# The first of three transformer stages: from two rounds of four groups to one loop with three groups in flight

## Chip, cores and metric

One Trainium2 chip, one of its cores. The metric is the device time of one execution in microseconds (us). The kernel before takes 1017.9 us, the median of 3 runs (1016.67 to 1022.94).

## What is computed

`x` holds 64 sequences of 64 rows with 128 features, 4096 rows, and `ctx` a context of the same shape. Four blocks follow each other, each with a residual; all of the work is fp32 but for the quantised products at the end.

```
def first_block(tgt, memory):              # tgt = layernorm(x)
    q, k, v = tgt @ Wq.T + bq, tgt @ Wk.T + bk, tgt @ Wv.T + bv
    sa = softmax(q k^T / sqrt(128)) @ v @ out_proj_w.T + out_proj_b
    x = ln(tgt + sa, g1, be1)
    q1, k2, v2 = x @ wq.T + bq, memory @ wk.T + bk, memory @ wv.T + bv
    x = ln(x + softmax(q1 k2^T / sqrt(128)) @ v2, g2, be2)
    return ln(x + relu(x @ w1.T + b1) @ w2.T + b2, g3, be3)
x = x + first_block(layernorm(x), ctx)
x = x + moe_block(layernorm(x))            # causal attention over 16 heads, router, 2 of 8 experts
x = x + cross_attention(layernorm(x), ctx) # 16 heads
x = x + bitlinear_ffn(layernorm(x))        # ternary weights, 8 bit rows, 512 hidden
```

Attention goes over the 64 rows of one sequence (in the second block over the batch).

## The kernel before, in words

The rows are cut into 32 tiles of 128 and 8 groups (`NG`) of four tiles, 512 rows. There are three stages. A (lines 300 to 956) is the first block; B the second with its experts; C the third and fourth. Between them the rows go through DRAM. A handover to the next stage waits for all groups.

Each engine has its own program: TensorE (PE) multiplies and transposes into eight PSUM banks, ScalarE (ACT) copies out of PSUM with bias, relu or exp, VectorE (DVE) does reductions and two-operand work, GpSimd (POOL) the roots of the variances and some additions, and SyncE (SP) issues the loads and stores. Every handover is a semaphore; each engine works its program strictly in the written order, so that order is the schedule.

Stage A before: two rounds of `NS` = 4 groups. Group s owns banks 2s and 2s+1 and 13 buffers of 512 columns. The helper `skewed` writes out a phase: each of its stages runs one group behind the stage ahead of it.

```
skewed(rows_T, context_T, queries, keys, scores(0))
skewed(values, keys2, values2)
skewed(probs_T(0), attend(0), project, stream_T(0))
skewed(normed_T(0), queries2, scores(1))
skewed(probs_T(1), attend(1), stream_T(1))
skewed(normed_T(1), up, down, stream_T(2))
```

Those are PE's six phases (lines 1492 to 1497); the other engines have phases to match. A phase ends before the next begins on that engine, and a round before the next round. Per group: the rows' statistics (`dve_stats`, lines 844 to 859: four bn_stats and seven small operations), root and shift on POOL (`pool_rstd`, lines 398 to 403), normalisation of four tiles on ACT (`act_apply`, line 609), transposes of rows and context, q and k with features on partitions (512 columns each), scores by tile. Softmax: DVE takes maximum and difference on the two 64 by 64 diagonal blocks (lines 920, 924), ACT the exp in SBUF (line 664), DVE the row sum (line 931) and reciprocal, POOL the product (line 466); then PE turns the probabilities and ACT copies them. The attended product gives features by rows, transposed; so do the output projection (`project`, 512 columns) and `down`. Each of the three residuals is added in that form (line 940) and turned back by four transposes (`stream_T`) so that bn_stats can read rows. The last phase multiplies by g3 and adds x and be3 (lines 947, 949; the sum of x and be3 is POOL's, line 471), and SP stores the rows.

Copies out of PSUM in stage A have one line, 656 (with a bias, or plain); relu is line 670. All matrix products have line 1305; transposes have 1391 in stage A and 1379 in the others.

Stage C (PE from line 1673, ACT from 756, DVE from 1224, POOL from 551) is already one loop of passes: pass f attends group f, quantises group f−1 and finishes group f−2, and prepares f+1. It loads and turns the context again for every group (`c_context_T`, `c_context`): the turn stands behind the copy of the turned rows, and the query product waits for the context's copy.

## Time and profile before

| what | us |
|---|---|
| median of 3 runs | 1017.9 |
| profiled execution | 1021.77 |
| its span, first to last instruction | 1020.0 |
| busy in the span: PE 754.7, DVE 608.4, ACT 511.2, POOL 377.6 | |
| stage A, to the end of its last row addition | 254.3 |
| stages B and C, from there | 765.7 |

The busy times are sums over instructions. A matmul's end is modelled, since matmuls are pipelined: a busy PE is not one at its peak. The granted clock of PE is given as a share of 2.4 GHz; it has two levels, 1.2 and 2.4 GHz, shown as 0.50 and 1.00, and means between them.

### The profile page before, as it was taken

Reading aid. Unit: us, or ns where it says so; the run is one execution under the profiler, and the core shown is the slowest. Engines: PE = TensorE matmul, PEld = TensorE weight load, DVE = VectorE, ACT = ScalarE, POOL = GpSimd, SP = SyncE. Lnnn points to the kernel's source line nnn. Section 1 sums busy time; section 2 is a strip of 40 time slices with the busy share of each in tenths; the row PEclk is TensorE's granted clock in tenths of the full one; section 3 lists DMA queues with packets and bytes.
Section 4 is the critical chain, followed back from the end, with each engine's and each line's share of the span. In section 5 each row is a group of like instructions: output and inputs, shape, how many; then the busy total and the mean of one; then the engine's idle time right before and its main releaser. Section 6 shows DMA issues by size and latency. Waiting matters only on the chain.

```text
span 1020.0 us, 14949 instructions
## 1 busy us (share of the span) xinstructions
PE 754.7 (74%) x5226; PEld 543.4 (53%) x5234; DVE 608.4 (60%) x1782; ACT 511.2 (50%) x990; POOL 377.6 (37%) x472
## 2 busy tenths in 40 slices
PE   3977968886499888998218999408987887878733
PEld 2755456633277666776216777303665565556532
DVE  5464335525358888778444554402478778876864
ACT  4766376563356666655111212104366767686554
POOL 6124112412212555444547665387154332110100
PEclk9998979788589999889658999755899999997975
DMA  9200010001400111001113333412010010000000
GB/s 289 64 1 1 10 32 1 1 1 31 93 1 11 33 33 32 23 27 30 50 42 80 87 95 85 132 39 52 11 32 22 24 40 1 22 22 9 3 11 21
DMA packets 37561, 40.69 MB, mean 40 GB/s; under 512 B 5424, under 2 KB 29040, under 8 KB 37360
## 3 DMA queue, kind: packets, MB, share of 16 engines
q1 hardware_dynamic: 31088, 26.34, 9.2%
q0 software_dynamic: 6400, 13.40, 5.0%
q8 instruction: 44, 0.72, 0.3%
q14 instruction: 29, 0.24, 0.1%
HBM read 24.35 MB, written 15.37 MB: 39 GB/s over the span
## 4 chain that ended last, share of the span: by engine, by line
PE 48%; DVE 23%; ACT 13%; issue 6%; POOL 6%; DMA 2%; SPq 1%; another core or an unknown queue 0%; DVEq 0%; ACTq 0%; POOLq 0%
PE banks L1305 38%; PE banks L1351 3%; DVE mx L865 3%; ACT arena L622 3%; POOL arena L577 2%; ACT arena L609 2%; PE banks L1379 2%; PE banks L1391 2%; DVE am L1199 2%; DVE arena L867 1%; PE banks L1625 1%; POOL xs_scratch L511 1%; PE banks L1608 1%; DVE arena L878 1%; ACT arena L787 1%
## 5 line engine op out<-in xcount | busy, mean ns | idle before, releaser
L1305 PE MATMUL banks<-arena 128*128 128x128 f32 (+1 forms) x2304 | 248.0, 350 | 11.2 <-DVE arena L878 5.6
L1305 PEld LDWEIGHTS banks<-arena 128*128 128x128 f32 (+1 forms) x2304 | 195.9, 176 | 61.8 <-issue 35.7
L1305 PE MATMUL banks<-arena,w_t 128*128 128x512 f32 x272 | 141.8, 643 | 17.7 <-ACT arena L765 12.4
L865 DVE TENSOR_REDUCE mx<-banks 128x16 f32<-128x1024 f32 x64 | 78.1, 1220 | 35.5 <-PE banks L1305 34.8
L635 ACT ACTIVATE arena<-banks 128x512 f32<-128x512 f32 x128 | 68.3, 598 | 54.5 <-PE banks L1351 54.5
L1305 PE MATMUL banks<-e_w,arena 128*128 x432 | 79.2, 321 | 3.8 <-DVE arena L1120 0.9
L1379 PE MATMUL banks<-ident,arena 128*128 128x128 f32 x192 | 34.9, 311 | 62.9 <-ACT arena L609 45.1
L548 POOL DMA_INDIRECT arena<-xs_scratch,row_i x72 | 68.0, 944 | 35.0 <-DVE arena L1114 18.5
L1305 PEld LDWEIGHTS banks<-arena,w_t 128*128 128x128 f32 x272 | 48.9, 205 | 59.5 <-issue 27.3
L867 DVE TENSOR_TENSOR arena<-banks,mx 128x1024 f32<-128x1024 f32 x64 | 78.4, 1225 | 2.2
L1351 PE MATMUL banks<-ident,arena 128*128 128x128 f32 x512 | 72.2, 292 | 8.5 <-DVE arena L867 8.4
L1391 PE MATMUL banks<-ident,arena 128*128 128x128 f32 x256 | 46.5, 319 | 43.0 <-ACT arena L609 26.8
L511 POOL DMA_INDIRECT xs_scratch<-arena,slot_i x64 | 62.3, 974 | 38.5 <-issue 20.2
L1305 PE MATMUL banks<-w_t,arena 128*128 128x128 f32 x384 | 57.7, 301 | 25.3 <-ACT arena L639 15.8
L577 POOL DMA_INDIRECT arena<-y_scratch,yp_i x64 | 60.9, 952 | 38.1 <-DMA y_scratch<-arena 19.4
L1305 PEld LDWEIGHTS banks<-w_t,arena 128*128 128x128 f32 x384 | 53.0, 211 | 37.5 <-ACT arena L629 15.1
L1305 PEld LDWEIGHTS banks<-e_w,arena 128*128 128x128 f32 x432 | 60.8, 194 | 18.6 <-issue 16.3
L1351 PEld LDWEIGHTS banks<-ident,arena 128*128 128x128 f32 x512 | 62.2, 151 | 12.0 <-DVE arena L867 11.5
L1391 PEld LDWEIGHTS banks<-ident,arena 128*128 128x128 f32 x256 | 35.0, 163 | 62.2 <-issue 22.0
L940 DVE SCALAR_TENSOR_TENSOR arena<-banks,cols,arena 128x512 f32<-128x512 f32 x24 | 18.0, 748 | 79.2 <-PE banks L1305 79.2
L401 POOL TENSOR_TENSOR small_a<-small_a,minus_half 128x4 f32<-128x4 f32 x24 | 25.7, 1069 | 104.3 <-DVE small_a L859 104.3
L1379 PEld LDWEIGHTS banks<-ident,arena 128*128 128x128 f32 x192 | 24.3, 159 | 72.2 <-issue 53.3
(228 smaller groups left out, 1319.9 us busy)
## 6 DMA issues: line engine op xcount, KB each, us to landing
y_scratch<-arena SPq DMA_DIRECT2D x36, 128.0 KB, 2.3
x_scratch<-arena SPq DMA_DIRECT2D x8, 256.0 KB, 2.3
x_scratch<-arena SPq DMA_DIRECT2D x16, 128.0 KB, 2.3
arena<-in_ctx SPq DMA_DIRECT2D x8, 256.0 KB
out<-arena SPq DMA_DIRECT2D x8, 256.0 KB, 2.4
x_all<-x_scratch SPq DMA_DIRECT2D x2, 896.0 KB, 9.0
arena<-xs_scratch,row_i POOLq DMA_INDIRECT x72, 2.6
e_w<-in_L_ffn_w SPq DMA_DIRECT2D x1, 1024.0 KB, 7.9
```

Of the source, the lines that this page charges most:

```text
L401: gp.tensor_tensor(out=at[4], in0=at[3], in1=minus_half[:, :], op=ALU.pow).then_inc(L["rs"], 1)
L511: gp.indirect_dma_start(out=xs_dram, out_offset=bass.IndirectOffsetOnAxis(ap=slot_i[:, k, t:t + 1], axis=0), in_=xg[:, k, t, :].bitcast(I3 ...
L548: gp.indirect_dma_start(out=gx[:, n % GBUF, t, :].bitcast(I32), out_offset=None, in_=xs_dram, in_offset=bass.IndirectOffsetOnAxis(ap=row_i ...
L577: gp.indirect_dma_start(out=yg[:, f % 2, k, t, :], out_offset=None, in_=y_dram, in_offset=bass.IndirectOffsetOnAxis(ap=yp_i[:, tile:tile + ...
L622: act.activation(km_T[:, j, :], banks[:, bank, :], ACT.Identity, bias=b_keys_m[:, ph, j:j + 1], scale=head_mask[:, j:j + 1]).then_inc(H["k ...
L635: act.activation(pr_T[:, k % 2, g, :, :, :], banks[:, 2 * (k % 2) + g, :].rearrange("p (r u k) -> p r u k", r=2, u=2), ACT.Exp).then_inc(H ...
L865: dve.reduce_max(of_unit(mx, k), unit_scores(k), X).then_inc(H["sub"], 1)
L867: dve.tensor_tensor(out=unit_probs(k), in0=unit_scores(k), in1=of_unit(mx, k).unsqueeze(2).to_broadcast([P, 16, SEQ]), op=ALU.subtract).th ...
L1305: return pe.matmul(dst, lhsT, rhs, start=start, stop=stop, skip_group_check=True)
L1351: last = pe.transpose(bank_tiles(2 * c + g)[:, 2 * pair + u, :], pr[:, c, g, pair, 2 * u:2 * u + 2, :].rearrange("p j k -> p (j k)"), iden ...
L1379: last = pe.transpose(bank_tiles(bank)[:, t, :], tiles[:, t, :], ident[:, :])
L1391: last = pe.transpose(bank_tiles(2 * s + bank)[:, t, :], tiles[:, t, :], ident[:, :])
```

## The change

- Stage A becomes one loop of NG + 3 = 11 passes. In pass p each engine works on group a = p (first attention), b = p − 1 (second attention), c = p − 2 (up, relu, down) and d = p − 3 (third normalisation and result). The buffers are no more one set per group but one or two per purpose; banks too: 0 for rows, q and values, 1 for b's products, 2 and 3 for scores and turned probabilities of the two attentions, 4 and 5 for the attended product of both, 6 and 7 for context, up and down.
- The output projection is folded into the values: once, ahead of the loop, PE multiplies the value weights with the projection's; the product's bias goes into a row. `project` and its copy vanish.
- The attended product has the probabilities as its stationary operand and gives rows; the values have a 129th column of ones, which gives the sum of the probabilities. Probabilities are turned as differences, and ACT takes the exp as it copies them out of PSUM. DVE multiplies by the reciprocal of the sum and adds the residual in one operation per tile. The down product gives rows in the same way: 16 products of 128 columns for 4 of 512. The three `stream_T` go.
- Residuals are needed as rows as well as transposed: POOL computes them with wide operations (g times the normalised rows, plus be), six of 128 x 512 a pass. The row table grows from 9 to 16 rows.
- The turned context of each group stays in SBUF (`kv_all`, 8 groups); stage C uses it and no longer loads, turns and copies the context.
- At the start x comes in parts of 2 and 6 groups instead of 4 and 4, the second behind the weights; the context in parts of one group, in two buffers. `ident` is made first on POOL, the other constants after the first two roots.

```diff
--- before.py
+++ after.py
...
+    for p in range(NG + 3):
+        if p + 2 < NG:
+            sp.wait_ge(A["ctx_T"], p + 1)
+            context_in(p + 2)
+        if p >= 3:
+            x1_out(p - 3)
+    for par in range(2):
+        sp.wait_ge(A[f"out{par}"], 16 * NG // 2)
...
-    c_context_in(0)
     sp.wait_ge(R["moved"], 1)
...
+PASSES = NG + 3
+STATS_3_1_2 = ((3, 3), (1, 0), (2, 1))
+APPLY_2_3_1 = ((2, 2), (3, 3), (1, 0))
+BOTH = ((1, 0), (2, 1))
+WIDE = (("r1", 1), ("r1b", 1), ("r2", 2), ("r2b", 2), ("bias", 0), ("start", 3))
...
+def attended_rows(t):
+    return banks[:, 4 + t // 2, (t % 2) * (D + 1):(t % 2) * (D + 1) + D]
...
+    def norm_a(place, n):
+        at = a_small(place)
+        before = nth(STATS_3_1_2, place, n)
+        pool_rstd(gp, LA, before, at)
+    def wide(out, a, row, op):
+        gp.tensor_tensor(out=out[:, :, :], in0=a, in1=row.to_broadcast([P, GT, D]), op=op).then_inc(A["wide"], 1)
+    def a_pass(p):
+        a, b, c, d = p, p - 1, p - 2, p - 3
+        if 0 <= b < NG:
+            gp.wait_ge(LA["ap"], (nth(APPLY_2_3_1, 1, b) + 1) * GT)
+            if b >= 1:
+                gp.wait_ge(A["y"], (nth(BOTH, 2, b - 1) + 1) * GT)
+            wide(a_r1, a_xh1[:, :, :], ROW_G1, ALU.mult)
+            gp.wait_ge(A["wide"], nth(WIDE, "r1", b) + 1)
+            wide(a_r1, a_r1[:, :, :], ROW_BE1, ALU.add)
+        if 0 <= d < NG:
+            norm_a(3, d)
+        if 0 <= c < NG:
+            gp.wait_ge(LA["ap"], (nth(APPLY_2_3_1, 2, c) + 1) * GT)
+            if c >= 1:
+                gp.wait_ge(A["y3"], c)
+            wide(a_r2, a_xh2[:, :, :], ROW_G2, ALU.mult)
+            gp.wait_ge(A["wide"], nth(WIDE, "r2", c) + 1)
+            wide(a_r2, a_r2[:, :, :], ROW_BE2, ALU.add)
+        if a < NG:
+            gp.wait_ge(L0["ap"], (a + 1) * GT)
+            if a >= 1:
+                gp.wait_ge(A["y"], (nth(BOTH, 1, a - 1) + 1) * GT)
+            wide(a_xb, a_xn[:, a % 2, :, :], ROW_AO, ALU.add)
+        if 0 <= d < NG:
+            if d >= 2:
+                gp.wait_ge(A[f"out{d % 2}"], (d // 2) * 16)
+            wide(a_x1[:, d % 2, :, :], x_all[:, d * GT:d * GT + GT, :], row_vec[:, 1:2, :], ALU.add)
+        if a + 2 < NG:
+            pool_rstd(gp, L0, a + 2, small_first(a + 2))
+        if a < NG:
+            norm_a(1, a)
+        if 0 <= b < NG:
+            norm_a(2, b)
...
+    def exp(k, n):
+        act.wait_ge(A["p_T"], nth(BOTH, k, n) + 1)
+        for r in range(2):
+            rows = slice(SEQ * r, SEQ * r + SEQ)
+            act.activation(a_pt[rows, k - 1, :, rows], bank_tiles(1 + k)[rows, :, rows], ACT.Exp, scale=SINGLE_SCALE).then_inc(A["p_out"], 1)
...
+    def a_pass(p):
+        a, b, c, d = p, p - 1, p - 2, p - 3
+        if a < NG:
+            take(a_q[:, :], banks[:, 0, :], "q", a + 1, "qk_out", bias=col("a_q"))
+            take(a_k[:, :], banks[:, 2, :], "k", a + 1, "qk_out", bias=col("a_k"))
+        if 0 <= c < NG:
+            apply(2, c, lambda t: a_y2[:, t, :], a_xh2)
+        if 0 <= b < NG:
+            take(a_res1[:, :], banks[:, 1, :], "n1_T", b + 1, "res1", bias=col("be1"), scale=col("g1"))
+        if a < NG:
+            take(a_v[:, :, 0:D], bank_tiles(0), "v", a + 1, "v_out", func=ACT.Copy)
+        if 0 <= c < NG:
+            take(a_res2[:, :], banks[:, 6, :], "n2_T", c + 1, "res2", bias=col("be2"), scale=col("g2"))
+        if 0 <= b < NG:
+            take(a_q1[:, :], banks[:, 1, :], "q1", b + 1, "q1_out", bias=col("c_q"))
+        if 0 <= c < NG:
+            hidden(c, 0, 1)
+        if a < NG:
+            exp(1, a)
+            take(a_k2[:, a % 2, :], banks[:, 1, :], "k2", a + 1, "k2_out", bias=col("c_k"))
+        if 0 <= c < NG:
+            hidden(c, 2)
+        if 0 <= b < NG:
+            exp(2, b)
+        if a + 1 < NG:
+            apply_first(a + 1)
+        if a < NG:
+            take(a_v2[:, a % 2, :, 0:D], bank_tiles(0), "v2", a + 1, "v2_out", func=ACT.Copy)
+        if 0 <= c < NG:
+            hidden(c, 3)
+        if 0 <= d < NG:
+            apply(3, d, lambda t: a_y3[:, t, :], a_xh3)
+        if a + 1 < NG:
+            source(a + 1)
+        if a < NG:
+            apply(1, a, lambda t: a_y1[:, t, :], a_xh1)
...
-    def c_context(f):
-        act.wait_ge(C["ctx_T"], f + 1)
-        act.activation(kv_T[:, :], banks[:, 5, :], ACT.Copy).then_inc(C["kv"], 1)
...
             c_round_h(f - 2, 1)
-        if nxt:
-            c_context(f + 1)
...
+    def a_attended(k, n, rows, y):
+        at = nth(BOTH, k, n)
+        dve.wait_ge(A["pv"], at + 1)
+        over = rc_a[:, k - 1, :]
+        link(dve.reciprocal(over.rearrange("p (b u) -> p b u", b=2), banks[:, 4:6, 0:2 * (D + 1)].rearrange("p b (u c) -> p b u c", c=D + 1)[:, :, :, D:D + 1].rearrange("p b u a -> p b (u a)")), A["xg"], nth(BOTH, k, n) + 1)
+        for t in range(GT):
+            dve.scalar_tensor_tensor(out=y[:, t, :], in0=attended_rows(t), scalar=over[:, t:t + 1], in1=rows[:, t, :], op0=ALU.mult, op1=ALU.add).then_inc(A["y"], 1)
+        dve.wait_ge(A["y"], (at + 1) * GT)
+    def a_pass(p):
+        a, b, c, d = p, p - 1, p - 2, p - 3
+        if 0 <= d < NG:
+            dve.wait_ge(A["dn"], d + 1)
+            dve.wait_ge(A["wide"], nth(WIDE, "r2b", d) + 1)
+            link(dve.tensor_tensor(out=a_y3[:, :, :], in0=bank_tiles(7), in1=a_r2[:, :, :], op=ALU.add), A["y3"], d + 1)
+            a_stats(3, d, a_y3)
+        if a < NG:
+            a_shift(1, a)
+        if 0 <= b < NG:
+            a_shift(2, b)
+        if 0 <= d < NG:
+            dve.wait_ge(LA["ap"], (nth(APPLY_2_3_1, 3, d) + 1) * GT)
+            dve.tensor_tensor(out=a_xh3[:, :, :], in0=a_xh3[:, :, :], in1=row_vec[:, 0:1, :].to_broadcast([P, GT, D]), op=ALU.mult).then_inc(A["x3"], 1)
+            dve.wait_ge(A["x3"], d + 1)
+            dve.wait_ge(A["wide"], nth(WIDE, "start", d) + 1)
+            dve.tensor_tensor(out=a_x1[:, d % 2, :, :], in0=a_xh3[:, :, :], in1=a_x1[:, d % 2, :, :], op=ALU.add).then_inc(A["out"], 1)
+        if a + 2 < NG:
+            first_stats(a + 2)
+        if a < NG:
+            dve.wait_ge(A["wide"], nth(WIDE, "bias", a) + 1)
+            a_attended(1, a, a_xb, a_y1)
+            a_stats(1, a, a_y1)
+        if 0 <= b < NG:
+            dve.wait_ge(A["wide"], nth(WIDE, "r1b", b) + 1)
+            a_attended(2, b, a_r1, a_y2)
+            a_stats(2, b, a_y2)
...
+    def scores(k, n):
+        if k == 1:
+            pe.wait_ge(A["qk_out"], 2 * n + 2)
+            to_rows(2, a_q, lambda t: a_k[:, t * P:(t + 1) * P]).then_inc(A["s"], 1)
+        else:
+            pe.wait_ge(A["q1_out"], n + 1)
+            if n >= 1:
+                pe.wait_ge(A["p_out"], (nth(BOTH, 2, n - 1) + 1) * 2)
+            to_rows(3, a_q1, lambda t: a_k2[:, n % 2, t * P:(t + 1) * P]).then_inc(A["s"], 1)
...
+    def attend(k, n, values):
+        at = nth(BOTH, k, n)
+        pe.wait_ge(A["p_out"], (at + 1) * 2)
+        if at >= 1:
+            pe.wait_ge(A["y"], at * GT)
+        for t in range(GT):
+            last = mm(pe, banks[:, 4 + t // 2, (t % 2) * (D + 1):(t % 2 + 1) * (D + 1)], a_pt[:, k - 1, t, :], values[:, t, :])
+        last.then_inc(A["pv"], 1)
+    def down(c, *tiles):
+        pe.wait_ge(A["h"], (c + 1) * FB)
+        for t in tiles:
+            for f in range(FB):
+                last = mm(pe, bank_tiles(7)[:, t, :], a_h[:, f, t * P:(t + 1) * P], w_t[:, BLOCKS.index(("f2", f)), :], start=f == 0, stop=f == FB - 1)
+        if GT - 1 in tiles:
+            last.then_inc(A["dn"], 1)
+    def a_pass(p):
+        a, b, c = p, p - 1, p - 2
+        nxt = a + 1 < NG
+        if a < NG:
+            pe.wait_ge(A["src"], a + 1)
+            mm(pe, banks[:, 0, :], weight("a_q"), a_src[:, :]).then_inc(A["q"], 1)
+            if a >= 1:
+                pe.wait_ge(A["p_out"], (nth(BOTH, 1, a - 1) + 1) * 2)
+            mm(pe, banks[:, 2, :], weight("a_k"), a_src[:, :]).then_inc(A["k"], 1)
+        if 0 <= b < NG:
+            pe.wait_ge(LA["ap"], (nth(APPLY_2_3_1, 1, b) + 1) * GT)
+            pe.wait_ge(A["k2_out"], b + 1)
+            pe_tiles(pe, 1, a_xh1).then_inc(A["n1_T"], 1)
+        if a < NG:
+            pe.wait_ge(A["qk_out"], 2 * a + 1)
+            if a == 0:
+                pe.wait_ge(W["fused"], 7)
+            to_rows(0, a_src, lambda t: w_vo[:, :]).then_inc(A["v"], 1)
+        if 0 <= c < NG:
+            pe.wait_ge(LA["ap"], (nth(APPLY_2_3_1, 2, c) + 1) * GT)
+            pe.wait_ge(A["kv"], min(c + 3, NG))
+            pe_tiles(pe, 6, a_xh2).then_inc(A["n2_T"], 1)
+        if 0 <= b < NG:
+            pe.wait_ge(A["res1"], b + 1)
+            mm(pe, banks[:, 1, :], weight("c_q"), a_res1[:, :]).then_inc(A["q1"], 1)
+        if a < NG:
+            scores(1, a)
+        if 0 <= c < NG:
+            pe.wait_ge(A["res2"], c + 1)
+            if c >= 1:
+                pe.wait_ge(A["y3"], c)
+            up(c, 0)
+        if 0 <= b < NG:
+            scores(2, b)
+        if 0 <= c < NG:
+            up(c, 1)
+        if a < NG:
+            probs_T(1, a)
+            if b >= 0:
+                pe.wait_ge(A["q1_out"], b + 1)
+            mm(pe, banks[:, 1, :], weight("c_k"), kv_all[:, a, :]).then_inc(A["k2"], 1)
+        if 0 <= c < NG:
+            up(c, 2)
+        if 0 <= b < NG:
+            probs_T(2, b)
+        if a < NG:
+            pe.wait_ge(A["v_out"], a + 1)
+            to_rows(0, kv_all[:, a, :], lambda t: weight("c_v")).then_inc(A["v2"], 1)
+            attend(1, a, a_v)
+        if 0 <= c < NG:
+            up(c, 3)
+            down(c, 0, 1)
+        if 0 <= b < NG:
+            pe.wait_ge(A["v2_out"], b + 1)
+            attend(2, b, a_v2[:, b % 2, :, :])
+        if nxt:
+            rows_T(a + 1)
+            if c >= 0:
+                pe.wait_ge(A["h"], (c + 1) * FB)
+            context_T(a + 1)
+        if 0 <= c < NG:
+            down(c, 2, 3)
...
+    pe.transpose(banks[:, 7, 0:P], weight("a_v"), ident[:, :]).then_inc(W["turned"], 1)
+    pe.wait_ge(W["turned"], 2)
+    mm(pe, banks[:, 7, P:2 * P], w_turned[:, :], weight("a_o"))
+    mm(pe, banks[:, 7, 2 * P:3 * P], col("a_v").to_broadcast([P, P]), weight("a_o")).then_inc(W["turned"], 1)
...
-    def c_context_T(f):
-        pe.wait_ge(C["ctx_in"], (f + 1) * 16)
+    def c_queries(f):
         pe.wait_ge(C["src"], f + 1)
-        pe_tiles(pe, 5, ctx_t).then_inc(C["ctx_T"], 1)
-    def c_queries(f):
-        pe.wait_ge(C["kv"], f + 1)
         mm(pe, banks[:, 5, :], weight("d_q"), src_T[:, :]).then_inc(H["q"], 1)
...
-        mm(pe, banks[:, 5, :], weight("d_k"), kv_T[:, :]).then_inc(H["k"], 1)
+        mm(pe, banks[:, 5, :], weight("d_k"), kv_all[:, f, :]).then_inc(H["k"], 1)
```

## Rows read from the trace of the kernel before

**Rows 1.** Busy time by stretch: stage A; clock, DMA share and GB/s at the end

```profile
core 0: us, PE busy (x) PEld busy (x) DVE busy (x) ACT busy (x) POOL busy (x), PEclk, DMA share, GB/s
0.00:254.30 254.30, 192.43 (x880) 125.97 (x880) 123.23 (x490) 146.24 (x297) 74.73 (x128) 0.90 0.14 43
```

**Rows 2.** Chain that ended last (start, length, what): the end of stage A

```profile
253.56 0.70 DVE arena L949
```

**Rows 3.** The chain in stage A's first round, and one turn of stage C

```profile
72.10 0.41 DVE small_a L920
...
73.91 0.69 DVE small_a L931
...
86.08 0.81 DVE stats_a L847 x4
...
87.91 0.65 DVE arena L940
...
90.47 1.02 POOL small_a L401
...
91.79 1.50 ACT arena L609 x4
93.29 0.67 ACT arena L656
93.96 0.59 ACT arena L670
...
99.99 5.42 PE banks L1305 x12
...
745.90 0.63 PE banks L1379 x4
```

**Rows 4.** Groups by line and shape: busy, mean ns, idle before and its releaser

```profile
L656 ACT ACTIVATE arena<-banks 128x512 f32<-128x512 f32 x48 | 27.2, 596 | 15.7 <-PE banks L1391 13.1 <-PE banks L1305 2.5
...
L664 ACT ACTIVATE arena<-arena 64x256 f32<-64x256 f32 x32 | 13.2, 413 | 10.6 <-DVE arena L924 10.1
...
L471 POOL TENSOR_TENSOR arena<-x_all,row_vec 128x512 f32<-128x512 f32 x8 | 9.9, 1269 | 0.0
...
L947 DVE TENSOR_TENSOR arena<-arena,row_vec 128x512 f32<-128x512 f32 x8 | 5.5, 688 | 3.6 <-ACT arena L609 3.6
```

**Rows 5.** Timeline of DVE in stage C: reciprocal and four scaled additions out of PSUM

```profile
865.19 0.26 DVE L874 RECIPROCAL rc<-banks 128x16 f32<-128x16 f32 x1
...
867.23 1.12 DVE L1215 SCALAR_TENSOR_TENSOR arena<-banks,am,arena 128x128 f32<-128x128 f32 x4 [1.15 <-issue]
```

**Rows 6.** Busy time by stretch, between the rounds; PE's timeline there

```profile
130.00:140.00 10.00, 4.76 (x20) 3.96 (x21) 2.80 (x5) 8.46 (x23) 1.48 (x2) 0.50 0.18 54
...
134.78 1.12 PE L1391 MATMUL banks<-ident,arena 128*128 128x128 f32 x4 [9.01 <-ACT arena L609]
```

**Rows 7.** Chain at stage C's start, and ACT's timeline in one of its passes

```profile
688.43 1.10 PE banks L1379 x4
...
690.21 2.09 PE banks L1305 x2
...
860.69 0.57 ACT L765 ACTIVATE arena<-banks 128x512 f32<-128x512 f32 x1
861.16 1.07 ACT L635 ACTIVATE arena<-banks 128x512 f32<-128x512 f32 x2
862.48 0.69 ACT L616 ACTIVATE arena<-banks,b_heads 128x512 f32<-128x512 f32 x1 [0.25 <-PE banks L1305]
```

**Rows 8.** Chain at the start, and a DMA issue (count, KB, us to landing)

```profile
8.71 10.18 DMA ctx_now<-in_ctx
...
row_vec<-in_rows SPq DMA_DIRECT2D x1, 576.0 KB, 7.5
```

**Rows 9.** Timelines of POOL and DVE in stage A, one DVE operation twice

```profile
80.85 3.73 POOL L471 TENSOR_TENSOR arena<-x_all,row_vec 128x512 f32<-128x512 f32 x3
...
84.09 0.52 DVE L850 TENSOR_TENSOR small_a<-stats_a 128x4 f32<-128x4 f32 x1
...
122.02 0.17 DVE L850 TENSOR_TENSOR small_a<-stats_a 128x4 f32<-128x4 f32 x1
```

## What the change is expected to do to the time

> **What bounds the kernel now.** I read the busy time by stage first. The first stage ends at 254.3 us, a quarter of the run, and in it no engine is full: PE shows 192.4 us, but that is modelled occupancy; ACT has 146.2, DVE 123.2, POOL 74.7 [rows 1]. Then the chain that ended last: the stage closes with the last row addition of group 7 at 254.26 [rows 2], and the chain of 0 to 254 changes engine every one to three instructions. So the stage is bound by hand-overs, not by an engine. Last I read durations, as distances in that chain where instructions follow each other [rows 3] and as means by line [rows 4]. At high clock twelve products of 512 columns take 5.42 us, 0.45 each; four transposes or four products of 128 columns are as many columns. One such unit that an engine waits for costs 0.63 with its end [rows 3].
>
> For one group before: 13 wide products, 36 transposes and 24 narrow products, 13 + 9 + 6 = 28 units, 12.6 us of PE. The stage takes 254.3 / 8 = 31.8 us a group.
>
> **The change: sums by engine.** PE: 8 wide, 24 transposes, 40 narrow: 24 units, 10.8 us. ACT loses one biased copy (0.67) and two plain ones (0.60): about 18.4 becomes 16.5 us. DVE drops two row sums and three column residuals and gains two divisions by the sum and a row addition: about 16 both times. POOL loses two products of about 1.0 and gains five wide operations of 1.27: about 9 becomes 13. No engine is relieved by more than 2 us of the 31.8; what changes is which waits stand in a ring. So the forecast is the length of that ring.
>
> **The ring of a full pass.** Pass p serves groups a, b, c, d = p, p−1, p−2, p−3. Call Y the moment when DVE has divided group a's first attention. Then, with durations of [rows 3 to 5]:
> - DVE: statistics 1.83 (86.08 to 87.91), second division 1.40 (reciprocal 0.26 and four products 1.12, by the nearest rows), statistics 1.83; POOL root and shift 1.40 with the hand-over; ACT second normalisation of four tiles 1.50. Together 8.0. The matmul of the second attention waits for Y, because both attentions use banks 4 and 5; with its end it needs 0.8 and is covered by the first statistics. Behind it on PE wait the turning of the next rows and context and half of the down product, then q and k: 2.4 + 0.9, done at Y+3.3, before ACT needs them at Y+4.8.
> - ACT, in its written order: first residual 0.67, values 0.58, second residual 0.67, q1 0.67, two relu 1.2, exp 0.83, k2 0.67, relu 0.6, exp 0.83, first normalisation of the next rows 1.5, v2 0.58, relu 0.6, third normalisation 1.5: 10.9. The second up product stands on PE behind the second scores, which wait for q1's copy; that leaves ACT waiting 0.6. Sum 11.5.
> - DVE stands waiting for that third normalisation; behind it are its two row operations 1.4 (0.69 each), the statistics of the rows two passes on 1.83 and the first division 1.40: 4.7 with the hand-over.
>
> 8.0 + 11.5 + 4.7 = 24.2 us at high clock. Moved to POOL but not in the ring: five wide operations from Y+6.5 to Y+15.3; DVE needs the last at Y+21. Were that cover gone, each costs 1.27.
>
> The clock: in this ring PE ends half of the down product about Y+19 and waits some 5 us for the next Y. Before, PE waited 9 us up to 134.78, and the ten microseconds around it show 0.50 [rows 6]; at that level a wide product costs 2.09 / 2 = 1.04 and four transposes 1.10 [rows 7]. With those prices up to q and k, k's copy ends at Y+8.2 and pushes the second normalisation from 6.5 to 8.2, 1.7 later. From below the price is nothing. I take 1.4, near the upper end: 25.6 us a pass. By the Trainium skill, "TensorE: Matmul & The Clock Gate", section "HAM oscillation — how this bites in real kernels", a loop that idles PE in every turn pays the throttled start in every turn; by that alone every pass would pay the full 1.7, 25.9.
>
> **The passes.** Start: the first context of 1 MB lands at 18.9 today, as the last of 4.7 MB with x, the weights and the row table of 576 KB [rows 8]. Now the first context is 256 KB and the row table 16 rows instead of 9, 1 MB: 4.4 MB to its end, in proportion 17.6 (bounds 15 and 19). Then turn 0.6, copy 0.6, folding the output projection into the values (a transpose, two narrow products, three small copies: 0.8 on the path, by estimate from those rows), q 0.6, two copies 1.35, scores 0.6, shift 1.81, turn 0.6, exp 0.83, attend 0.6, division 1.4 and some hand-overs 0.2: Y(0) at 27.7. Y(1) comes 14.9 later: statistics, root, normalisation 4.7, two copies 1.35, residual 0.67, q1 and scores 1.25, two shifts 3.6, statistics 1.8, division 1.4: 42.6. Pass 2 has no third normalisation; its second attention waits for the fourth relu, so 8.0 + 10.0 of ACT + 1.8 of PE stand where Y and the first statistics' 1.8 stood: 18.0, 60.6. Passes 3 to 5 take 25.6 each, pass 6 lacks the row statistics (23.8), pass 7 also the next rows' normalisation (22.2): 122.8, Y(7) = 183.4. Pass 8 runs to the start of group 7's second normalisation: 9.4 (8.0 and the clock), ACT without group a's work 8.2, row operations 1.4, division 1.4, statistics 1.8, root 1.4, together 23.6: 207.0. Then normalisation 1.5, turn 0.6, residual 0.7, up 0.6, four relu 2.4, group 6's third normalisation and row operations 2.9, y3 0.7, statistics 1.8, root 1.4, normalisation 1.5, row operations 1.4: 222.5. Fill and tail have some 20 PE hand-overs of which I let a third find the low clock at 0.45 each: 3. The stage ends at 225.5, 28.8 earlier.
>
> **The last stage.** Its turning of the context goes. At its start PE turns it at 688.43 and q starts at 690.21; now q can start where the turn did: 1.8 saved. In the passes ACT copies the context from 860.69 to 861.26, the query product waits for it, and the queries' copy starts at 862.48 [rows 7]; without it the exp of 1.07 begins some 0.4 earlier, ends at about 861.9, and the queries' copy follows: 0.6 in each of 7 passes, 4.2. Bounds: nothing (if DVE's work takes over) and 1.0 a pass, the copy and the turn. I take 6.0 in all, with nothing and 8.8 as ends. Eight context loads leave SP's queue; nothing waits there for them. The middle stages keep their instructions: 0, bounds ±3.
>
> **Sum.** The profiled execution took 1021.8 us (span 1020.0). 1021.8 − 28.8 − 6.0 = 987.0. That execution is 3.9 above the median of 1017.9, so at the median 983.
>
> **Rivals.**
> - *Clock low all through the first stage.* For it: PE has only 10.8 us of columns in a pass of 25, against 12.6 in 31.8 but in dense bursts. Against: the stage's mean is 0.90 today [rows 1]. At 1.04 to 1.10 per unit the ring becomes 30.1 (the relus wait for every up product): 5 × 4.5 more, and 9 more in fill and tail, 31.5. 983 + 31.5 = 1014.5. By the Trainium skill's section named above this is what a loop that is never dense enough would do.
> - *DVE and POOL in each other's way; slower than before.* DVE's first small subtraction of a statistics set took 0.52 while POOL's x-row addition ran, 0.17 alone [rows 9]: 0.35 lost until POOL ended. The loop has 6 such POOL operations a pass instead of one a group at 1.27. If each held DVE in the ring for its whole length, a pass costs 7.6 more, eight passes 61: 1044. It decides against the change once 34.8 / 8 = 4.4 us a pass are lost, three and a half full collisions. Against it: at Y+6.5 to 15.3 DVE has one statistics set, with over 2 us of slack before the scores come, and two shifts that read one SBUF operand. The Trainium skill's "SBUF — State Buffer", section "Who interferes with whom", says that a DVE instruction with two SBUF inputs and a POOL one that reads SBUF block each other whole, which the 0.52 agrees with.
> - *More gain.* Clock high and last stage at its best: −1.4 × 5 − 3 − 2.8 gives 970.
> - *The third group brings nothing:* some wait I count as covered keeps the pass at 28.5; 983 + 5 × 2.9 + 3 = 1000.
>
> **How the numbers follow.** Forecast 0.66 (own range 973 to 994); more gain 0.10; pass of 28.5 0.10; low clock 0.08; ports 0.06. The range reaches from 966 to 1010 and leaves out the upper part of the low clock case, the ports, and a little below. One per cent, about what a measurement can tell here, is 10 us. Faster by over that: the first three, 0.86. Within it: low clock, 0.08. Slower: 0.06.
>
> **What would show it.** Right: the stage's last row addition near 225; divisions of first attentions 25 to 26 us apart in the middle; ACT nearly unbroken for 11 us between the second and third normalisation; DVE idle before the row multiplication, released by ACT; PE idle some 5 us before the second attention, and a lower clock after that; in the last stage q's copy 0.6 earlier against the rounding. Wrong: DVE's small operations at 0.5 to 1.3 beside POOL's wide ones in the ring; passes near 30 at a clock of 0.5; a PE wait on anything but the division; the last stage as long as before.

## The result, and the profile after

The kernel after takes 1006.63 us (median of four runs, 997.68 to 1008.66), the one before 1020.42 beside it (four runs, 1016.67 to 1024.86): the ratio is 0.984, with a 95% interval of 0.98 to 0.988. The change gains 13.8 us at the median, where the forecast of 983.0 stood for 34.8. The profiled execution took 1008.66 with a span of 1006.6.

Busy time by stretch, the kernel after: first stage (its row is the answer to [rows 1]), middle stages, last stage.

```profile
core 0: us, PE busy (x) PEld busy (x) DVE busy (x) ACT busy (x) POOL busy (x), PEclk, DMA share, GB/s
0.00:248.40 248.40, 173.46 (x965) 127.08 (x965) 132.34 (x528) 134.69 (x274) 104.15 (x151) 0.93 0.15 46
248.40:685.00 436.60, 321.51 (x2370) 250.93 (x2370) 256.53 (x754) 158.96 (x320) 209.08 (x245) 0.82 0.20 52
685.00:1006.60 321.60, 241.52 (x1944) 165.15 (x1952) 229.25 (x541) 200.59 (x366) 94.24 (x100) 0.88 0.06 16
```

The same three stretches of the kernel before lasted 254.3, 430.5 and 335.2 us. So the first stage, which was to give 28.8, gives 5.9; the middle stages, whose code is the same, take 6.1 back; the last stage, forecast at 6.0, gives 13.6. For the last two, another execution of each kernel is shown below; the first is the miss.

The first stage now ends with this row addition; it answers to [rows 2] (chain of waits: start, length, what).

```profile
247.73 0.70 DVE arena L995
```

It was forecast for 225.5. First divisions of the first attention begin (DVE's timeline, line 976) at 30.58, 48.11, 67.47, 95.62, 123.70, 151.20, 176.88 and 200.72. Y, the end of such a division, is 1.13 later. From Y to Y a full pass takes 28.15, 28.08 and 27.50, not 25.6.

ACT's timeline in the pass that begins with Y at 124.83, from the second normalisation (132.76) to the third (146.05). The predicted run of 11.5 us lies between the end of the one and the end of the other:

```profile
132.76 1.64 ACT L688 ACTIVATE arena<-arena,small_a 128x128 f32<-128x128 f32 x4
...
138.03 0.69 ACT L679 ACTIVATE arena<-banks,cols 128x512 f32<-128x512 f32 x1 [1.06 <-PE banks L1376]
139.78 0.69 ACT L679 ACTIVATE arena<-banks,cols 128x512 f32<-128x512 f32 x1 [1.06 <-PE banks L1376]
...
142.52 0.77 ACT L694 ACTIVATE arena<-banks 64x256 f32<-64x256 f32 x2
143.31 1.65 ACT L642 ACTIVATE arena<-x_all,small 128x128 f32<-128x128 f32 x4
...
146.05 1.64 ACT L688 ACTIVATE arena<-arena,small_a 128x128 f32<-128x128 f32 x4
```

From 134.40 to 147.69 it is 13.3 us, and in it ACT waits twice for an up product, 1.06 us each. PE's timeline beside it shows why:

```profile
124.98 1.64 PE L1376 MATMUL banks<-arena 128*128 128x129 f32 x8 [4.20 <-DVE arena L976]
...
130.25 1.88 PE L1376 MATMUL banks<-arena,w_t 128*128 128x512 f32 x4
...
134.45 0.66 PE L1372 MATMUL banks<-ident,arena 128*128 128x128 f32 x4 [0.98 <-ACT arena L688]
135.12 1.12 PE L1376 MATMUL banks<-arena,w_t 128*128 128x512 f32 x2
136.08 1.05 PE L1376 MATMUL banks<-arena 128*128 128x128 f32 x8
136.97 1.02 PE L1376 MATMUL banks<-arena,w_t 128*128 128x512 f32 x2
137.83 1.05 PE L1376 MATMUL banks<-arena 128*128 128x128 f32 x8
138.72 1.02 PE L1376 MATMUL banks<-arena,w_t 128*128 128x512 f32 x2
139.58 0.60 PE L1372 MATMUL banks<-ident,arena 128*128 128x128 f32 x4
...
143.96 1.02 PE L1376 MATMUL banks<-arena,w_t 128*128 128x512 f32 x2
146.21 2.05 PE L1376 MATMUL banks<-w_t,arena 128*128 128x128 f32 x16 [1.23 <-ACT arena L679]
```

From 134.45 to 144.98 PE has no pause: every product begins where the last one left off, mostly 0.86 to 0.90 later. And each product is two instructions: one product of 512 columns is "x2", four of 128 columns are "x8", while four transposes are "x4" and take half as long, 0.43 to 0.44. The groups by line and shape count the same way:

```profile
L1376 PE MATMUL banks<-arena,w_t 128*128 128x512 f32 x112 | 61.8, 655 | 1.4 <-ACT arena L679 1.4
...
L1376 PE MATMUL banks<-kv_all,w_t 128*128 128x512 f32 x16 | 8.2, 594 | 0.0
```

These are 128 instructions for 8 wide products in each of 8 groups. Read so, PE's own work for a group is, by estimate from these distances, 8 × 0.87 + 6 × 0.44 + 10 × 0.89 = 18.5 us, and before it was 13 × 0.87 + 9 × 0.44 + 6 × 0.89 = 20.6. That makes PE the largest engine of a pass, above ACT's 16.5.

DVE's waits in the same pass stand where the forecast put them, for the scores and for the third normalisation:

```profile
137.17 0.88 DVE L960 TENSOR_REDUCE top<-banks 64x4 f32<-64x256 f32 x2 [2.74 <-PE banks L1376]
147.72 0.69 DVE L992 TENSOR_TENSOR arena<-arena,row_vec 128x512 f32<-128x512 f32 x1 [6.95 <-ACT arena L688]
```

The clock around PE's pause of 4.20 us, which ends at 124.98 (windows of two microseconds; they answer to [rows 6]):

```profile
126.00:128.00 2.00, 2.00 (x11) 2.00 (x11) 1.86 (x11) 0.50 (x1) 1.08 (x2) 0.50 0.03 8
128.00:130.00 2.00, 2.00 (x16) 2.00 (x15) 1.83 (x12) 1.74 (x5) 0.13 (x1) 0.79 0.12 36
130.00:132.00 2.00, 2.00 (x9) 0.99 (x9) 1.51 (x5) 1.17 (x3) 1.84 (x3) 1.00 0.33 99
```

After the pause PE runs at 1.2 GHz (0.50) and is back at 2.4 in the window from 130, before q and k (the row at 130.25 above). The second normalisation starts at Y + 7.93 instead of Y + 6.5.

The chain of waits where the last stage starts answers to [rows 7]: the query product follows ACT's copy of the turned rows at once, and the context's turn and copy are gone from between.

```profile
686.75 1.10 PE banks L1372 x4
...
687.88 0.61 ACT arena L822
...
688.53 2.09 PE banks L1376 x2
```

### The profile page after: what moved, and what is told of

Same layout as the page of the kernel before. It is cut to its first block, busy times and chain, and to the rows that moved or that the text cites. A ratio compares the mean times of both kernels' runs of the same rounds, so it can differ in the third digit from the quotient of the medians.

```text
span 1006.6 us, 15156 instructions
## 1 busy us (share of the span) xinstructions
PE 736.5 (73%) x5279; PEld 543.2 (54%) x5287; DVE 618.1 (61%) x1821; ACT 494.2 (49%) x959; POOL 407.5 (40%) x495
## 4 chain that ended last, share of the span: by engine, by line
PE 47%; DVE 24%; ACT 13%; issue 7%; POOL 6%; DMA 2%; SPq 0%; another core or an unknown queue 0%; DVEq 0%; ACTq 0%; POOLq 0%
PE banks L1376 37%; PE banks L1372 4%; PE banks L1422 4%; DVE mx L919 3%; ACT arena L688 2%; POOL arena L610 2%; DVE am L1265 2%; ACT arena L655 2%; DVE arena L921 2%; PE banks L1703 2%; ACT arena L679 1%; POOL xs_scratch L544 1%; PE banks L1686 1%; ACT arena L642 1%; DVE arena L976 1%
## 5 line engine op out<-in xcount | busy, mean ns | idle before, releaser
L1376 PE MATMUL banks<-arena 128*128 128x128 f32 (+2 forms) x2304 | 246.3, 349 | 30.9 <-DVE arena L976 19.0
L1372 PE MATMUL banks<-ident,arena 128*128 128x128 f32 x320 | 58.2, 311 | 96.3 <-ACT arena L642 56.0
L1372 PEld LDWEIGHTS banks<-ident,arena 128*128 128x128 f32 x320 | 41.5, 159 | 120.4 <-issue 71.4
L668 ACT ACTIVATE arena<-banks 128x512 f32<-128x512 f32 x128 | 68.0, 597 | 57.8 <-PE banks L1422 57.7
L1376 PE MATMUL banks<-w_t,arena 128*128 128x128 f32 x448 | 68.7, 310 | 30.8 <-ACT arena L672 15.8
L1376 PE MATMUL banks<-arena,w_t 128*128 128x512 f32 x160 | 88.0, 656 | 3.0 <-ACT arena L679 1.4
L1376 PEld LDWEIGHTS banks<-w_t,arena 128*128 128x128 f32 x448 | 62.8, 220 | 43.4 <-ACT arena L662 15.2
L1422 PE MATMUL banks<-ident,arena 128*128 128x128 f32 x512 | 73.7, 298 | 5.0 <-DVE arena L921 4.7
L679 ACT ACTIVATE arena<-banks,cols 128x512 f32<-128x512 f32 x80 | 55.9, 701 | 32.3 <-PE banks L1376 28.9
L1422 PEld LDWEIGHTS banks<-ident,arena 128*128 128x128 f32 x512 | 64.3, 155 | 8.7 <-DVE arena L921 8.3
L413 POOL TENSOR_TENSOR small<-small,minus_half 128x4 f32<-128x4 f32 x24 | 24.5, 1021 | 93.1 <-DVE small L913 93.1
L808 ACT ACTIVATE arena<-banks 128x512 f32<-128x512 f32 x34 | 20.3, 597 | 81.2 <-PE banks L1376 81.2
L413 POOL TENSOR_TENSOR rstd<-var_e,minus_half 128x4 f32<-128x4 f32 x16 | 17.0, 1061 | 93.9 <-DVE var_e L913 93.9
```

The lines of the kernel that those rows point to most:

```text
L413: gp.tensor_tensor(out=at[4], in0=at[3], in1=minus_half[:, :], op=ALU.pow).then_inc(L["rs"], 1)
L668: act.activation(pr_T[:, k % 2, g, :, :, :], banks[:, 2 * (k % 2) + g, :].rearrange("p (r u k) -> p r u k", r=2, u=2), ACT.Exp).then_inc(H ...
L679: act.activation(out, b, func, **how).then_inc(A[sem], 1)
L808: act.activation(hr[:, par, :, :], banks[:, 2 + par, :].rearrange("p (t f) -> p t f", t=2), ACT.Gelu).then_inc(E["hr"], 1)
L1372: last = pe.transpose(bank_tiles(bank)[:, t, :], tiles[:, t, :], ident[:, :])
L1376: return pe.matmul(dst, lhsT, rhs, start=start, stop=stop, skip_group_check=True)
```

## The experiments

The theory after this reading: PE's products, each twice as long as I had priced them, stand in the ring of a pass through ACT's waits for the up products, and the third normalisation, last in ACT's order, passes all of it on to DVE. The rivals were the clock alone and POOL in DVE's way.

**An up product done twice.** In `up`, on PE:

```
+                if f < 3:
+                    mm(pe, banks[:, 7 - f % 2, :], weight("f1", f), a_res2[:, :])
                 mm(pe, banks[:, 7 - f % 2, :], weight("f1", f), a_res2[:, :]).then_inc(A["up"], 1)
```

> Three of the four up products of each group are issued twice (the result stays the same), so PE has 24 extra products of 512 columns. Theory (an fp32 product of 512 columns is two instructions of 0.44, and PE works without a pause from the turned second residual to the third up product, so it stands in the ring): 3 x 0.87 = 2.6 us more per pass in passes 2 to 9; divisions of first attentions 30 us apart instead of 27.5; stage A ends 18 to 22 later, near 268. Rival, as predicted (0.45 a product, mostly beside ACT's own work): at most 1.3 a pass, end near 258. Rival (the low clock after PE's wait is what lengthens the pass): the wait is unchanged, so only the same 1.3.

One execution: 1025.74 us. The first stage ends at 271.28, 22.9 later than in the profiled kernel after and a little above the 18 to 22 expected; divisions lie 29.9 and 30.1 us apart where they lay 28.1 and 27.5. Busy time by stretch, from one division to the next:

```profile
101.50:131.40 29.90, 23.49 (x126) 17.15 (x126) 16.82 (x65) 16.52 (x34) 12.25 (x15) 0.94 0.06 18
```

Three products more are six instructions more (126 where 120 stood). Over the stage each of the 24 costs 22.9 / 24 = 0.95 us; in these two passes it is 0.6 (where the pass beside it, of 28.1, had the lower clock, 0.89 against 0.94) and 0.9. The unedited stage itself ends up to 1.5 us apart from execution to execution (248.42, 247.07 and 246.93 in the kernel after and the two runs below that leave it alone). So PE's time stands in the ring, and a product costs about 0.9, not 0.45.

**Third normalisation earlier.** In ACT's order of a pass:

```
             if 0 <= c < NG:
+                if 0 <= d < NG:
+                    apply(3, d, lambda t: a_y3[:, t, :], a_xh3)
                 hidden(c, 0, 1)
...
-            if 0 <= d < NG:
-                apply(3, d, lambda t: a_y3[:, t, :], a_xh3)
```

> On ACT alone the third normalisation moves from the end of the pass to ahead of the first relu. Theory (the ring runs through ACT's whole list because DVE stands waiting for that normalisation with the first division behind it): DVE is released about 7 us earlier, the next limit is PE with 18.4 us of work and the second attention behind the down product; passes of 21 to 23 instead of 27.5, stage A ends near 220, the whole 25 to 30 shorter. Rivals (clock, or DVE and POOL in each other's way, lengthen the pass): the same work collides as before, gain under 4.

Median 977.65 us (974.21 to 982.11, four runs), ratio to before 0.9594 (0.9538 to 0.9651). The first stage ends at 222.28, and full passes take 21.4 us.

The expectation held. Busy time by stretch of a pass, and PE's timeline with the two pauses that are left in a turn:

```profile
109.20:130.59 21.39, 19.18 (x120) 14.44 (x120) 17.85 (x66) 16.39 (x35) 12.27 (x15) 1.00 0.09 26
```
```profile
119.74 0.66 PE L1372 MATMUL banks<-ident,arena 128*128 128x128 f32 x4 [0.98 <-ACT arena L688]
...
131.51 0.71 PE L1376 MATMUL banks<-w_t,arena 128*128 128x128 f32 x4 [1.24 <-ACT arena L679]
```

The pause before the second attention is gone, and with it the low clock (1.00 for the whole pass): 19.2 us of PE and 2.2 of pauses are the 21.4. One place in the written order of ACT was worth twice the whole change. It holds the same work as the kernel after; the 26.1 us that the first stage gains come from opening the ring which the forecast had priced at 25.6 a pass and which cost 27.5 to 28.2. That shows the ring through the third normalisation to be real; it does not by itself show what made it too long.

**PE kept at work in the pause.** Before the second attention, on PE:

```
+                if 0 <= c < NG:
+                    if a < NG:
+                        pe.wait_ge(A["v2_out"], a + 1)
+                    for _ in range(4):
+                        mm(pe, banks[:, 0, :], weight("a_q"), kv_all[:, 0, :])
```

> Four unneeded fp32 products of 512 columns into bank 0 (3.5 us) fill PE's 4.2 us wait for the first division. Theory of the clock (the wait drops PE to 1.2 GHz, so that k's copy ends 1.5 after the second normalisation could start): second attention, turns, down half, q and k run at full clock, 1.5 less per pass in passes 3 to 8, stage A ends 7 to 10 earlier, near 240. If the clock is not in the ring: no change, or later by what the extra products delay.

Median 1012.03 us (1003.39 to 1016.78, four runs), ratio to before 0.9892 (0.983 to 0.9955). The expectation missed for the stage and held for the clock. Busy time by stretch over five passes, of the kernel after and of this one:

```profile
60.00:185.00 125.00, 99.88 (x588) 76.20 (x586) 77.28 (x306) 77.23 (x160) 54.14 (x63) 0.95 0.05 16
```
```profile
60.00:185.00 125.00, 111.81 (x632) 78.26 (x631) 78.33 (x306) 77.83 (x161) 55.02 (x64) 1.00 0.05 16
```

At 1.00 throughout, two full passes take 26.1 us each instead of 28.1 and 27.5: 1.4 to 2.0 for the clock, where the forecast took 1.4. The clock alone does not explain the pass: with it held up, 26.1 stand against the 24.2 forecast for the high clock, and these 1.9 are left. But the first pass with the extra products takes 31.6 instead of 28.2, and from the division at 201.07 to the end of the stage it is 55.3 where it was 47.7: there the four products come where PE has no pause, and they are work like any other. The stage ends at 256.39.

**POOL's wide operations doubled.** Each of the six in a pass is issued once more, into a tile that nobody reads:

```
+            gp.tensor_tensor(out=a_dup[:, dups[0] % 6, :, :], in0=a, in1=row.to_broadcast([P, GT, D]), op=op)
+            dups[0] += 1
```

> Each of POOL's six wide operations of a pass is done once more, into a scratch buffer: 7.6 us more on POOL per pass. Theory (these operations stand beside the ring; DVE's small operations that they block have 2.7 us before the scores come): 0 to 1 a pass, stage A ends at 248 to 255. Rival (DVE and POOL in each other's way set the pass): up to 7.6 a pass, stage A ends near 290.

One execution: 1006.8 us. The first stage ends at 253.59, 5.2 later, and the three full passes take 27.8 to 28.0. POOL's busy time in the stage rises by 59.5 us, to 163.6, and that costs 5.2 us, which come behind the full passes, in the last ones and the tail. A full pass with twice the POOL work is longer by 0.5 us at most, so POOL's own share in what a full pass lost is small. The contention itself is real. Timeline of DVE in the kernel after, beside two of POOL's operations that run from 131.31 to 133.93:

```profile
132.09 0.53 DVE L904 TENSOR_TENSOR small_a<-stats_a 128x4 f32<-128x4 f32 x1
132.53 0.16 DVE L905 TENSOR_TENSOR small_a<-stats_a 128x4 f32<-128x4 f32 x1
...
132.80 1.16 DVE L908 SCALAR_TENSOR_TENSOR small_a<-small_a 128x4 f32<-128x4 f32 x1
```

Some 1.4 us are lost in two small operations, and 2.74 us of DVE's waiting follow them in that pass.

**The context turned again.** Only in the last stage, loads, turn and copy of each group's context as before the change:

```
+                pe_tiles(pe, 5, ctx_t).then_inc(A["ctx_T"], 1)
...
-                mm(pe, banks[:, 5, :], weight("d_k"), kv_all[:, f, :]).then_inc(H["k"], 1)
+                mm(pe, banks[:, 5, :], weight("d_k"), kv_T[:, :]).then_inc(H["k"], 1)
```

> The changed kernel with one of its parts undone, in the last stage alone: the context of each group is loaded, turned and copied there again instead of being read from the kept one. Theory (four turns on TensorE, 0.6 us of the trace, and the ScalarE copy behind them, 0.6 us, stand in the ring of a pass of the last stage): a pass goes from 33.85 us back to 34.8 us, the start of the stage is 1.8 us longer, in all +8 us in the last stage (7 to 10) and nothing in the first stage (its end stays at 248.4 us, give or take 1). Time about 1014 us. Rival (the 13.6 us that the last stage lost came from the clock, as some passes before happened to be run at the low level): the passes stay within 0.3 us of 33.85 us, the stage gains less than 3 us.

Median 1014.57 us (1008.69 to 1024.88, nine runs), ratio to before 0.9967 (0.993 to 1.0003), an interval that reaches 1. The first stage ends at 246.93, a little outside the 1 us allowed for it. Passes of the last stage are read from the row addition on POOL that each begins with; the kernel after and this one:

```profile
770.36 1.26 POOL L586 TENSOR_TENSOR arena<-x_all,row_vec 128x512 f32<-128x512 f32 x1 [11.39 <-DVE arena L1295]
...
804.41 1.26 POOL L586 TENSOR_TENSOR arena<-x_all,row_vec 128x512 f32<-128x512 f32 x1 [11.22 <-DVE arena L1295]
```
```profile
764.26 1.27 POOL L599 TENSOR_TENSOR arena<-x_all,row_vec 128x512 f32<-128x512 f32 x1 [12.39 <-DVE arena L1315]
...
799.22 1.27 POOL L599 TENSOR_TENSOR arena<-x_all,row_vec 128x512 f32<-128x512 f32 x1 [12.25 <-DVE arena L1315]
```

34.05 against 34.96, 0.91 a pass; others are 33.85 against 34.77, while the last is 34.8 in both. From its first normalisation (680.07) to the query product (685.50) the stage start takes 5.43, against 3.57 after (684.96 to 688.53): 1.86 more. The whole stage takes 326.8 against 321.6. So the kept context is worth 5.2 here, less than the 8 expected, because the start of this stage found the higher clock in this execution (0.77 over the stretch to its second row addition, against 0.69): that stretch is 52.8 us against 55.1. In the run with the third normalisation early, which keeps the context, the same stretch found 0.78 and took 50.3, and the stage 315.6. So between these executions the kept context gave 5 to 11 us, with the clock that each found. Seven passes and the start by their rows, 7 × 0.91 + 1.86, are 8.2, near the 8 expected; the rival, passes within 0.3 us of the old ones, falls.

**Both kernels once more.** Neither is edited.

> The kernel before, once more, for its middle stages alone: from the end of the first stage to the start of the last they took 430.5 us, with three passes of 26.7 us at the full granted clock, where the changed kernel and its variants took 433.1 to 436.7 us with none to two such passes. Theory (how many passes of the middle stage find the full clock differs from execution to execution): another number of them here, the stretch off 430.5 us by 1.5 us or more. Rival (the kernel before places them so each time): three again, 430.5 us within 1.

> The changed kernel, once more, for its middle stages alone: 436.5 us, with no pass of 26.7 us. Theory (chance of the execution): the stretch between 430 and 437 us, another number of such passes. Rival (the changed kernel places them so each time): no such pass again, 436.5 us within 1. The first stage ends at 248.4 us by both, within 1.5 us, as its passes are set by the ring and not by where the clock happens to rise.

One execution each: 1013.7 and 1003.62 us. Busy time by stretch, the last two stretches of the kernel before, then the three of the kernel after:

```profile
253.50:685.00 431.50, 311.74 (x2370) 244.28 (x2370) 255.62 (x753) 159.29 (x319) 209.07 (x245) 0.84 0.20 53
685.00:1011.80 326.80, 242.65 (x1976) 170.20 (x1984) 229.41 (x541) 205.49 (x374) 93.88 (x100) 0.89 0.08 21
```
```profile
0.00:247.10 247.10, 172.15 (x965) 125.98 (x965) 131.71 (x529) 134.59 (x274) 104.25 (x151) 0.94 0.15 46
247.10:680.20 433.10, 315.45 (x2370) 246.27 (x2370) 256.06 (x753) 158.94 (x320) 209.08 (x245) 0.83 0.20 52
680.20:1001.80 321.60, 241.57 (x1944) 165.21 (x1952) 229.16 (x541) 200.60 (x366) 94.24 (x100) 0.88 0.06 16
```

In this pair the first stage gives 6.4, the middle stages take 1.6, the last stage gives 5.2; together 10.0, the difference of the spans. The last stage of the kernel before is 326.8 us here and was 335.2 in the first execution; the run with the context turned again has 326.8 too. So 8.4 of the 13.6 us of the first pair are no work of the change: in the first execution the kernel before took 58.5 us to its second row addition at a clock of 0.67, here 52.8 at 0.77, and one of its passes took 39.4 at 0.83 where the same one here takes 34.8 at 1.00; smaller differences go the other way. For the middle stages the theory of chance holds for the kernel after (two passes of 26.72 us where there was none, 433.1 instead of 436.5), but the kernel before has three of them again: its 431.5 stands with the rival, and why its passes find the full clock more often stays open.

**Two more moves of the same kind.** On the run with the third normalisation early:

```
-                if a + 1 < NG:
-                    apply_first(a + 1)
                 if a < NG:
                     take(a_v2[:, a % 2, :, 0:D], bank_tiles(0), "v2", a + 1, "v2_out", func=ACT.Copy)
                 if 0 <= c < NG:
                     hidden(c, 3)
+                if a + 1 < NG:
+                    apply_first(a + 1)
...
+                if a < NG:
+                    scores(1, a)
                 if 0 <= c < NG:
                     pe.wait_ge(LA["ap"], (nth(APPLY_2_3_1, 2, c) + 1) * GT)
...
-                if a < NG:
-                    scores(1, a)
```

> The run with the third normalisation early, and two more moves of the same kind: ScalarE copies the second values and takes the last relu ahead of the next group's first normalisation, and TensorE computes the first scores ahead of the turn of the second normalised rows. Theory (a pass is now TensorE's own 19.2 us and the two pauses of 1.24 us, for the relu, and 0.98 us, for the second normalisation): the second pause goes and the first halves, a full pass goes from 21.4 to about 19.9 us (19.5 to 20.5), the first stage ends about 10 us earlier, at 212 us (209 to 216), time about 967 us. Rival (VectorE, busy 17.9 of the 21.4 us and without a pause from the first scores to the first division, closes the ring): the pauses of TensorE come back elsewhere, a pass stays at 21 us or more, the stage ends within 3 us of 222 us.

Median 971.97 us (966.45 to 979.38, four runs), ratio to before 0.9519 (0.9453 to 0.9585): the lowest median of this study, though its runs overlap with those of the third normalisation early; the difference is read from the first stage. Busy time by stretch of a pass, and PE's pause for the relu:

```profile
110.64:131.03 20.39, 19.48 (x123) 14.38 (x121) 17.23 (x66) 16.43 (x34) 12.74 (x15) 1.00 0.09 27
```
```profile
127.61 2.05 PE L1376 MATMUL banks<-w_t,arena 128*128 128x128 f32 x16 [0.78 <-ACT arena L679]
```

PE works 96% of the pass, the pause for the second normalisation is gone, the one for the relu has gone from 1.24 to 0.78. The pass is 20.4, in the range expected; the stage ends at 216.7, 5.6 earlier than with the first move alone and 0.7 outside its range. The rival with DVE as the bound would have kept 21 us or more.

## Why the prediction was wrong

The time lay in the range and the sign was right, but the gain was two fifths of the forecast. What failed is the price of a PE product in the first part, and it went on into every sum that used it.

- **The step that failed:** "twelve products of 512 columns take 5.42 us, 0.45 each". The row in [rows 3] holds twelve instructions, and those are six products: 0.9 each. The count by line would have told it: 13 wide products in 8 groups are 104, and the kernel before has a group of 208 instructions for them (its row below). From the same slip, "24 units, 10.8 us" for a group is 18.5, and a product that ACT waits for costs 1.06 from its start to ACT's (136.97 to 138.03), where 0.63 was read from four transposes. The doubled up products put the price at about 0.9.

```profile
L1305 PE MATMUL banks<-arena,w_t 128*128 128x512 f32 x208 | 105.4, 634 | 3.6 <-ACT arena L670 3.2 <-ACT arena L656 0.3
```

- **The reading that went with it:** "bound by hand-overs, not by an engine". The chain of the kernel before does not change engine every one to three instructions. In its first stage 43.6% of it are PE's products and 7.2% its transposes, in pieces of up to 46 instructions (one of them below). So PE held half of the chain before the change, and the change takes by the prices above only 2.1 us of PE's work from a group.

```profile
38.63 7.57 PE banks L1305 x46
```

- **The ring.** For the pass from Y at 124.83 to Y at 152.33, by its three parts: 8.0 with the clock's 1.4 was 9.4, measured 9.57 (Y to 134.40). ACT's run was 11.5, measured 13.29: the wait counted as 0.6 is 2.12, because the first and the second up product both stand in PE's unbroken row of products. DVE's 4.7 is 4.64. The ring is as written; 1.8 of the 1.9 us missing in this pass are in its middle part.
- **Where the 22.9 us of the first stage went.** Y(0) came at 31.7, 4.0 late: the context landed at 16.4, 1.2 earlier than taken, but from there to the scores' end the chain needs 8.7 where 4.6 were summed, and 1.2 more up to Y. In the 8.7, PE works 6.59 us without a pause, and the products of q and k alone, four instructions, take 3.62 there, against 1.88 in the row at 130.25. The granted clock reads 1.00 in both places; why the first are slower stays open. Y(1) is 2.6 later still, pass 2 1.4, passes 3 to 5 together 6.9, passes 6 and 7 3.5, the tail 4.5, with the forecast's 3 us for the low clock counted in the tail. They sum to 22.9. For the full pass above the rows show the cause. In the tail it is the same price, the low clock and a term left out: the two rows below, from the chain of waits, are group 7's four up products (clock 0.50 up to 234, 0.89 from there to 237) and its down product, which the sum does not name, and from the first of them to the third residual (241.29) it is 10.3 us where 5.9 were summed. That the price explains the start, pass 2 and passes 6 and 7 is argued from the count of products in them, not shown. The forecast's own terms for Y(0) and Y(1) add up to 27.6 and 14.8, 0.1 less each than it writes.

```profile
230.95 5.70 PE banks L1376 x8
...
237.41 3.85 PE banks L1376 x32
```

- **The clock** came out near its size, 1.4 and 2.0 in the two full passes that begin with a pause of PE (second normalisation at Y + 7.93 and Y + 8.52 instead of 6.5), and 1.4 to 2.0 by the run that holds the clock up. That is luck in part: the 1.7 was worked out with a product at 2.09 / 2 = 1.04, half its price, and with the low clock lasting through q and k, while the windows above show it gone before them. The two errors cancel. The pass from Y at 68.60 has no such pause; its second normalisation is 2.1 late because the second attention stands behind half of the down product. The pause at 124.98 is 4.2 where some 5 were foreseen. By the Trainium skill, "TensorE: Matmul & The Clock Gate", section "HAM oscillation — how this bites in real kernels", a loop that idles PE every turn pays a throttled start every turn. The windows above agree, with 0.50 after the pause. Holding the clock up with extra products saved nothing in the sum: the stage ended 8.0 us later.
- **The last stage** was forecast at 6.0 and gives 5.2 against the run with the context again, with a start at a lower clock in it; of the first pair's 13.6 the other 8.4 came with the executions. The start gave 1.86 (forecast 1.8), a pass 0.91 (forecast 0.6, inside its bounds).
- **The middle stages** were 0 ± 3: +6.1 in one pair, outside the bounds, and +1.6 in the other.
- **The rivals.** The one in which the third group brings nothing, with a pass of 28.5 and 1000 us, had the result nearest to it (passes of 27.5 to 28.2), though by a wait that had been priced too low, not by one taken for covered. Low clock all through falls with 0.93 for the stage, the port with the doubled operations. "More gain" was open to the change only in another order on ACT.

## What to carry to other kernels

Before pricing a matmul, count its instructions against the products in the code: the factor found there goes into every hand-over of the sum. In a software-pipelined loop with engines that work in a written order, look for the instruction at the end of one engine's order that another engine stands waiting for: moving it adds no work, and here it gained 26 us of a stage where the rebuilt loop had gained 6. Compare stages between executions before crediting a change with them: an unedited stage moved by 8 us between two executions, with another granted clock in each.

## What the hardware showed that was not expected

- The same 213 PE instructions of a middle-stage pass take 26.7 or 28.2 us. One pass of the kernel after, in its first execution and in the other, by busy time:

```profile
343.70:371.90 28.20, 25.59 (x213) 20.23 (x212) 23.24 (x69) 16.52 (x35) 14.35 (x19) 0.88 0.10 30
```
```profile
342.60:369.30 26.70, 22.54 (x213) 17.79 (x212) 23.07 (x69) 16.50 (x35) 14.29 (x18) 1.00 0.11 31
```

PE is busy 3 us longer at a granted clock of 0.88, and half of that reaches the pass; the other engines' busy times are the same to 0.2 us.

- A whole-row operation of DVE can be held too: in the run with the third normalisation early the row multiplication, 0.69 us in the rows above, took this long while POOL's wide operations ran (122.19 to 127.25; DVE's timeline):

```profile
126.09 1.72 DVE L992 TENSOR_TENSOR arena<-arena,row_vec 128x512 f32<-128x512 f32 x1
```
